# Expert pairs of two sorted batches spread over all attention cycles, with their fetches, row products, scatters and small loads moved

### What does this kernel compute?

```python
h = _layernorm(x) * (1 + ca) + sa
x = x + ga * attn(h)
h = _layernorm(x) * (1 + cb) + sb
x = x + gb * ffn(h)

# attn
attn = softmax((q @ k^T) * SCALE / TEMPERATURE * alpha + beta) * gamma      # 16 heads, 1024 x 1024
enhanced_v = v * (1.0 + ka)
out = (attn @ enhanced_v) @ Wproj + bproj

# ffn
t = (x @ W_in + b_in).reshape(B * S, -1)
probs = softmax(t @ W_gate + b_gate)
topv, topi = top_k(probs, 2); topv = topv / sum(topv)
route = zeros_like(probs).at[arange, topi].set(topv)
mid = relu(einsum('nd,edh->neh', t, W1) + b1)        # 8 experts, 128 -> 512
eout = einsum('neh,ehd->ned', mid, W2) + b2          # 512 -> 128
out = einsum('ne,ned->nd', route, eout) @ W_out + b_out
```

### Which lines change?

The pairs of batches 0 and 1 start 40 cycles after their batch's attention, 15 in 16 cycles, where before they started at 38, 5 in 4 cycles; a batch's 60 pairs so cover 64 cycles where they covered 48, and from cycle 104 on only single cycles are without a pair. Batch 2 still has two a cycle, from cycle 232 on where it was 230. The fetch of the second weights stands one cycle after the down product that closes the block before last, where it stood two after it (or two cycles before the block's first pair, if that is later). The row products move one cycle back. The scatters go two a cycle for eight cycles, where they went three a cycle for six. Of 37 small loads 21 are issued behind the copy of the first unit's maxima. The shares keep one buffer a batch, and the closing step of the fourth batch's first half stands three cycles later.

```diff
--- before.py
+++ after.py
@@ -55,7 +55,7 @@
 NS = SORTED * SBLOCKS
 BLOCKS = NS + (HALVES - FIRST_DENSE) * E
 UPS = BLOCKS * CH
-SORT = dict(count=18, rank=20, slots=21, scatter=25, up=38)
+SORT = dict(count=18, rank=20, slots=21, scatter=25, up=40)
 X1S = 5
 GBUFS = 6
 ADD_AFTER = 4
@@ -80,7 +80,7 @@
 
 UP_AT = []
 for b in range(SORTED):
-    pairs, cycles = (5, 4) if b < SORTED - 1 else (2, 1)
+    pairs, cycles = (15, 16) if b < SORTED - 1 else (2, 1)
     UP_AT += [batch_start(b) + SORT["up"] + cycles * i // pairs for i in range(SBLOCKS * CH)]
 UP_AT += [UP_AT[-1] + 1 + i for i in range(UPS - len(UP_AT))]
 FIRST_LATE = sum(c < CYCLES for c in UP_AT)
@@ -103,9 +103,8 @@
 
 
 def w2_cycle(n):
-    if n % SBLOCKS < 2 or not is_sorted(n):
-        return UP_AT[CH * n] - 2
-    return UP_AT[CH * n - 5] + 5
+    at = UP_AT[CH * n] - 2
+    return at if n < 2 or not is_sorted(n) else max(at, DOWN_AT[CH * n - 5] + 1)
 
 
 def turn_cycle(n):
@@ -113,7 +112,7 @@
 
 
 def row_cycle(n):
-    return DOWN_AT[CH * n + CH - 1] + 1
+    return DOWN_AT[CH * n + CH - 1] + 2
 
 
 def combine_start(b):
@@ -162,7 +161,7 @@
     for name in names:
         EXTRA[half_start(h) + stage(h)[name]].append(("p_" + name, h))
     if h >= FIRST_DENSE:
-        EXTRA[dense_end(h) + 1].append(("fin", h))
+        EXTRA[dense_end(h) + (1 if h == HALVES - 1 else 4)].append(("fin", h))
 for b in range(SORTED):
     EXTRA[batch_start(b) + SORT["rank"]].append(("p_rank", b))
 
@@ -306,7 +305,7 @@
         cnt4 = sb("cnt4", [P, E, CH])
         slot_f = sb("slot_f", [P, COLS]); slots = sb("slots", [P, 2, COLS], I32)
         found_f = sb("found_f", [P, SBLOCKS]); wrow = sb("wrow", [P, 2, SBLOCKS], I32)
-        shares = sb("shares", [P, 2, COLS])
+        shares = sb("shares", [P, SORTED, COLS])
         qk_scale = sb("qk_scale", [P, 2]); signal = sb("signal", [P, 1])
 
         stats = sb("stats", [P, B * NT, 6]); mv = sb("mv", [P, B * NT, 2]); rstd = sb("rstd", [P, B * NT])
@@ -416,6 +415,7 @@
             loads.append((brows[i:E * (CH + 1):CH + 1, :], a["L0_ffn_b1"][:, P * i:P * (i + 1)]))
         loads.append((brows[CH:E * (CH + 1):CH + 1, :], a["L0_ffn_b2"]))
         LOADED = 16 * len(loads)
+        AHEAD = 16
 
 
         def split_cycle(e):
@@ -437,8 +437,8 @@
 
             for b in range(SORTED):
                 i = c - batch_start(b) - SORT["scatter"]
-                if 0 <= 3 * i < COLS:
-                    return b, range(3 * i, min(3 * i + 3, COLS))
+                if 0 <= 2 * i < COLS:
+                    return b, range(2 * i, 2 * i + 2)
             return None, ()
 
         def combine_step(c, delay=0):
@@ -536,7 +536,7 @@
             for w in range(1, 3):
                 load_group(w)
             sp.wait_ge(sig("blocks_zero"), 3)
-            for dst, src in loads:
+            for dst, src in loads[:AHEAD]:
                 sp.dma_start(dst, src).then_inc(sig("loaded"), 16)
 
             for c in range(-LEAD, LAST):
@@ -563,6 +563,9 @@
                         sp.dma_start(vfac[:, b:b + 1], fac_dram[b * H:(b + 1) * H, :].rearrange("h (d o) -> (h d) o", o=1)).then_inc(sig("fac_loaded"), 16)
                 if c % PER == PER - 2 and 0 <= (c + 2) // PER < UNITS:
                     max_rows((c + 2) // PER)
+                if c == -2:
+                    for dst, src in loads[AHEAD:]:
+                        sp.dma_start(dst, src).then_inc(sig("loaded"), 16)
                 for e in range(E):
                     if c == split_cycle(e):
                         if e >= 2:
@@ -606,7 +609,7 @@
                         if done:
                             sp.wait_ge(sig("combined"), HT * (h + 1))
                     else:
-                        done = c == dense_end(h) + 2
+                        done = c == dense_end(h) + (2 if h == HALVES - 1 else 5)
                         if done:
                             sp.wait_ge(sig("y_ready"), h - FIRST_DENSE + 1)
                     if done:
@@ -1232,7 +1235,7 @@
                     dve.wait_ge(sig("routed"), h + 1)
                     ch.wait()
                     ch.link(tt(g0[:, :, :], route[:, :, :], (first, other)[k], ALU.mult))
-                    ch.did(red(shares[:, h // 2 % 2, NT * k + HT * (h % 2):NT * k + HT * (h % 2 + 1)], g0[:, :, :], X, ALU.add))
+                    ch.did(red(shares[:, h // 2, NT * k + HT * (h % 2):NT * k + HT * (h % 2 + 1)], g0[:, :, :], X, ALU.add))
 
             def take_ranks(b):
                 to = a_bank(("p_rank", b))
@@ -1295,7 +1298,7 @@
                 if k == 1:
                     dve.wait_ge(sig("half_combined"), NT * b + t + 1)
                 dve.wait_ge(sig(f"got{i % GBUFS}"), 16 * (i // GBUFS + 1))
-                stt(at, got[:, i % GBUFS, :], shares[:, b % 2, NT * k + t:NT * k + t + 1], at, ALU.mult, ALU.add).then_inc(sig("combined" if k else "half_combined"), 1)
+                stt(at, got[:, i % GBUFS, :], shares[:, b, NT * k + t:NT * k + t + 1], at, ALU.mult, ALU.add).then_inc(sig("combined" if k else "half_combined"), 1)
 
             def weigh(n):
                 dve.wait_ge(sig(f"route_loaded{n % 2}"), 16 * (n // 2 + 1))
```

### Where does the old version spend its time?

One profiled execution on the slowest core, in us unless ns is written; L12 is line 12 of the kernel. 1 busy time (PEld: TensorE's weight loads), 2 busy tenths in 40 slices (PEclk: granted clock), 3 DMA queues, 4 the chain that ended last, 5 costly groups with the idle time before them and its releaser, 6 DMA issues.

```text
span 1165.8 us, 20448 instructions
## 1 busy us (share of the span) xinstructions
PE 992.8 (85%) x6660; PEld 508.5 (44%) x6660; DVE 838.3 (72%) x1655; ACT 822.3 (71%) x1627; POOL 613.0 (53%) x1002
## 2 busy tenths in 40 slices
PE   4558899888988999888988988889887888878996
PEld 3223333323333344445543444455433445566675
DVE  6847788899999887667789886676888560027754
ACT  2048778677777788777877787777786677756774
POOL 3713476310003466666657776666467877826422
PEclk9559999999999999999999999999999999999998
DMA  3514656641111234544534534543325254465763
GB/s 120 154 42 141 211 196 212 201 127 31 52 49 59 91 113 146 149 120 121 140 99 115 156 113 138 155 128 115 110 88 168 90 164 129 133 211 178 225 210 107
DMA packets 102336, 154.77 MB, mean 133 GB/s; under 512 B 16524, under 2 KB 65480, under 8 KB 102232
## 3 DMA queue, kind: packets, MB, share of 16 engines
q1 hardware_dynamic: 86200, 99.61, 28.4%
q0 software_dynamic: 16032, 53.86, 15.2%
HBM read 108.36 MB, written 44.54 MB: 131 GB/s over the span
## 4 chain that ended last, share of the span: by engine, by line
PE 45%; DVE 17%; DMA 11%; ACT 10%; issue 7%; POOL 7%; SPq 1%; POOLq 0%; ACTq 0%; DVEq 0%
PE ps L669 13%; DVE mxp L1079 12%; PE ps L684 12%; DMA w<-w_dram,wrow 8%; ACT probs L934 5%; PE ps L648 5%; PE ps L650 3%; PE ps L649 3%; ACT mid L934 2%; POOL mid_lo L1443 1%; PE ps L917 1%; PE ps L815 1%; POOL xs_dram L1506 1%; PE ps L674 1%; PE ps L764 1%
## 5 line engine op out<-in xcount | busy, mean ns | idle before, releaser
L1079 DVE TENSOR_REDUCE mxp<-ps 128x1 f32<-128x512 f32 x1024 | 655.5, 684 | 173.9 <-PE ps L669 168.5
L934 ACT ACTIVATE probs<-ps 128x512 f32<-128x512 f32 x1024 | 556.1, 595 | 187.6 <-PE ps L674 184.9
L669 PE MATMUL ps<-K,Q 24*128 24x512 f32 x1024 | 266.4, 511 | 108.4 <-DVE mxp L1079 33.1
L669 PEld LDWEIGHTS ps<-K,Q 24*128 24x128 f32 x1024 | 104.6, 188 | 401.7 <-DVE mxp L1079 323.6
L684 PE MATMUL ps<-probs,V 128*32 128x512 f32 x2048 | 278.7, 617 | 0.0
L674 PE MATMUL ps<-Q,K 32*128 32x512 f32 x1024 | 261.2, 503 | 0.3
L934 ACT ACTIVATE mid<-ps,w 128x256 f32<-128x256 f32 (+1 forms) x244 | 127.9, 532 | 23.2 <-PE ps L650 18.0
L1443 POOL TENSOR_TENSOR mid_lo<-mid,mid_hi 128x256 fp32r<-128x256 f32 x172 | 125.7, 731 | 13.8
L1311 DVE TENSOR_TENSOR mid_lo<-mid,mid_hi 128x512 fp32r<-128x512 f32 (+1 forms) x72 | 56.6, 786 | 104.6 <-ACT mid L934 104.5
L1442 POOL CAST mid_hi<-mid 128x256 fp32r<-128x256 f32 x172 | 68.9, 401 | 95.6 <-ACT mid L934 95.0
L648 PE MATMUL ps<-mid_hi,w 128*128 128x256 f32 (+1 forms) x244 | 80.5, 330 | 29.3 <-DMA w<-w_dram,wrow 22.3
(11 more groups left out here) (246 smaller groups left out, 1310.7 us busy)
## 6 DMA issues: line engine op xcount, KB each, us to landing
w<-w_dram SPq DMA_DIRECT2D x32, 516.0 KB, 4.1
K<-k_dram SPq DMA_DIRECT2D x128, 96.0 KB
w_dram<-w SPq DMA_DIRECT2D x16, 512.0 KB, 4.0
o_dram<-oT SPq DMA_DIRECT2D x32, 256.0 KB, 2.3
Q<-q_dram SPq DMA_DIRECT2D x128, 48.0 KB
xs<-xs_dram SPq DMA_DIRECT2D x45, 128.0 KB, 2.9
es_dram<-erow SPq DMA_DIRECT2D x45, 128.0 KB
w_raw<-in_L_ffn_W SPq DMA_DIRECT2D x16, 256.0 KB, 4.3
```

The source lines that it names most:

```text
L669: mm(a_bank(("max", c, k, i)), Q[wm % BUFS][s, P * nt:P * (nt + 1)], K[wm % BUFS][s, HALF * mh:HALF * (mh + 1)], start=True, stop=True).th ...
L934: return act_fn(dst, b_bank(key)[part, cols] if src is None else src(b_bank(key)), func, **kw).then_inc(sig("b_drained"), 1)
L1079: red(mxp[:, wm % 2, i // 2, i % 2, 2 * k + j:2 * k + j + 1], a_bank(("max", c, k, j)), X, ALU.max).then_inc(sig("a_drained"), 1)
```

### How fast was the old version?

| what | value |
| --- | --- |
| median of 3 runs | 1164.26 us (1162.12 to 1170.2) |
| profiled execution | 1167.51 us, span 1165.8 us |
| busy: PE, DVE, ACT, POOL | 992.8, 838.3, 822.3, 613.0 us |
| chain that ended last | PE 45%, DVE 17%, DMA 11%, ACT 10%, issue 7%, POOL 7% |
| 412 to 601 us, pairs of batch 0 | PE 167.87, DVE 140.16, ACT 149.32, POOL 120.09 us busy of 189 |
| 601 to 650 us, no pairs | PE 44.51, DVE 45.09, ACT 36.66, POOL 32.57 us busy of 49 |
| 650 to 849 us, pairs of batch 1 | PE 176.78, DVE 154.26, ACT 156.25, POOL 130.45 us busy of 199 |
| 849 to 895 us, no pairs | PE 41.28, DVE 40.92, ACT 33.95, POOL 32.46 us busy of 46 |
| 895 to 1022 us, pairs of batch 2 | PE 106.33, DVE 39.94, ACT 87.46, POOL 100.03 us busy of 127 |
| filler matmul (L917) | 423 ns x256 records, two a filler |
| fetched weights | 4.0/4.1/5.6 us to landing (least, median, most) |

### Did it help?

Change in run time: -0.96%.

| what | before | changed |
| --- | --- | --- |
| median of 20 runs | 1168.06 us (1162.12 to 1175.41) | 1155.07 us (1149.83 to 1167.98) |
| ratio to before, 95% interval | | 0.9904 (0.9878 to 0.993) |
| profiled execution, span | 1167.51, 1165.8 us | 1165.19, 1163.5 us |
| mean granted clock in it | 0.953 | 0.940 |

The kernel became about 1% faster, 11 us by the ratio, where 36 had been forecast.

A forecast was written before the change was run, and what follows sets the result against it. The prediction took TensorE to bound cycles with pairs and VectorE those without. From 1164 us it took 10 (start), 18 (middle) and 10 (third batch), added 2 for sliding pairs: 1128 us, between 1110 and 1146.

The forecast's parts named there:

- the start: Before the first exponentials: 21 small loads issued behind the copy of the row maxima let it go earlier, saving 10 us.
- spreading the pairs: Middle cycles: at 15/16 pair a cycle, 128 cycles save 0.16 us each, 20 us, counted as 18.
- earlier weight fetches: Third batch: second-product fetch one cycle earlier cuts TensorE's 15.1 us of waits between 890 and 1030 us, saving 10 us.
- pairs that slide behind the attention: After the attention: everything starts two cycles later, so four pairs slide there, losing 2 us.
- the forecast pace: Middle cycles with 15/16 pair: TensorE needs 3.18 us busy, at 89% 3.57 us a cycle; VectorE about 3.0.
- The 2 us taken off 20: Middle cycles: the 20 us saving was counted as 18, since all engines are now near their limits.
- 0.43 us a cycle: Cycles without pairs: filler time taken off TensorE's busy time when pricing a pair at 0.89 us.
- The feared way to the other side: All 128 cycles: VectorE and TensorE alternate on three banks, staying at 3.9 us, +22 us, near 1168 us; slower 0.03.

### Why was the prediction wrong?

The forecast was 1128 us: 10 us from the start, 18 from spreading the pairs, 10 from earlier weight fetches, 2 lost to pairs that slide behind the attention. Measured was 1155.07 us, 27 us above that; against the kernel before it is a ratio of 0.9904, a gain of about 11 us.

**The main cause: GpSimd, which no term of the sum priced.** The change takes away the cycles free of pairs, and with them the place where GpSimd did its scatters and most of its row fetches. A scatter holds it about 1.3 us from start to start (597.33 to 598.64 us in the trace), so in a cycle of 3.6 us two of them and a pair's split (1.1 us) just fit (3.66 us), and with a weight fetch (1.3 us) they do not: such cycles took 4.93 and 6.03 us on GpSimd. The row fetches of batch 1 fell into cycles with two pairs, where GpSimd was busy for 43.68 of 54 us already and then for 55.30 of 70. The splits come late, ScalarE waits for them (32.0 us in all, 5.2 before), and TensorE waits for ScalarE.

The proof is by taking GpSimd's work away. With 12 of 16 scatters of two batches left out, cycles 152 to 165 went from 62.6 to 50.0 us and 216 to 229 from 57.3 to 49.8, with the same matmuls, and the kernel took 1143.39 us. With the row fetches and additions of one batch moved behind the attention, all work kept, cycles 232 to 254 went from 134.1 to 112.0 us, and the kernel took 1142.63 us. With both it took 1128.58 us. In profiled executions, the gains over the kernel before were then 9.3 us at the start, 21.5 us in cycles 104 to 231 and 8.0 us in 232 to 254, with 2.6 us lost behind cycle 255, next to the forecast 10, 18, 10 and 2. The changed kernel itself had 9.1, 1.4, -12.8 and +0.9 us, in an execution 10 us above its median. Cycles 0 to 103, ahead of the spread pairs, lost 1.8 us in the kernel with both edits and gained 3.8 us in the changed kernel, with 25.0 and 13.0 us at half clock in them for 17.9 before.

Not all of the lost time is GpSimd's. Cycles 152 to 165 had no pairs before and took 43.7 us; with pairs at the forecast pace they take 50.0, so 6.3 of the 18.9 us that they grew by were planned, and so were 5.7 of the 13.0 us of cycles 216 to 229.

Row fetches beside single pairs did no harm: those of batch 0 moved from cycles 158 to 172 to cycles 174 to 190, where cycles 168 to 215 took 172.3 us, 3.59 each.

**The failed step: the gain of 18 us from spreading the pairs, "I count 18, since all engines are now near their limits".** Cycles 104 to 231 gained 1.4 us in the profiled executions. The 2 us taken off 20 were a guess in place of a look at the fourth engine. TensorE, VectorE and ScalarE were worked out a cycle; GpSimd, at 53% of the span, was not. What had to be asked is what it did in the 28 cycles that were to get pairs. The trace before had the answer: from 604 to 648 us it was busy 30.50 of 44 us without a single pair, with scatters 1.27 us apart.

**Right: the pace of a full cycle.** Forecast were 3.57 us a cycle with TensorE at 89% of its time. Measured were 3.57 (171.3 us for 48 cycles) and 3.59 (172.3 for 48), with TensorE busy for 147.02 of 165 us, 89%; with few scatters, 14 cycles took 50.0 us, 3.57 each. One reading under it was off without harm: 0.43 us a cycle was taken off for the filler matmul, but that is one of a filler's two records, and from 601 to 650 us the fillers kept TensorE busy for 8.84 us in 16 cycles, 0.55 each. The feared way to the other side, TensorE and VectorE alternating on three banks at 3.9 us in every cycle, did not occur; the 28 cycles that took 4.5 and 4.1 us did so behind GpSimd.

**Right: the start, with 21 small loads issued behind the first copy of the maxima.** Forecast 10 us; cycle 0 starts 9.1 us earlier. With the loads alone moved the kernel took 1154.62 us for 1163.95, and the gain was still whole at cycle 255 (1007.4 for 1016.7 us). That part alone measures what the whole change does, so the rest of the change netted nothing that can be told from noise.

**A second step that failed: 10 us saved by fetching the second weights one cycle earlier.** The step read 15.1 us of TensorE's waits from 890 to 1030 us as time; 11.7 of them lie in cycles 232 to 254. Those went, to 2.0 us, but in the changed kernel these cycles took 134.1 us for 121.3, as batch 1's row fetches now fell into them. In the kernel with late row fetches, putting the fetch back one cycle brought TensorE's waits there from 1.4 to 8.6 us and left those cycles at 111.9 us for 112.0; other waits had filled the place. It cost 9.2 us in total by the medians and 5 by the ratios, behind the attention, where waits of 7.05 and 4.71 us appeared. What shortened cycles 232 to 254 from 121.3 to 112.0 us there was not separated: four pairs fewer and less time at half clock (6.8 for 20.5 us) both may belong to it.

**The four pairs that slid behind the attention** were priced at 2 us lost; from cycle 255 on the kernel needed 148.2 us for 149.1, so nothing is seen in the change itself; with late row fetches, which add work there, it needed 151.9.

**The clock made the loss larger.** It fell to half after stalls: TensorE stood still 2.40 us before 620.24 us and the granted clock was 1.2 GHz from 620.1 us for 17.1 us. From 100 us to the start of cycle 255 the changed kernel spent 75.1 us at half clock, the kernel before 30.7. The Trainium skill's page "TensorE: Matmul & The Clock Gate", section "HAM oscillation — how this bites in real kernels", describes a kernel in which waits of TensorE let its clock drop, so that the work after them starts slow. The trace agrees in that; the waits of that section are of 3 to 5 us and for DMAs, and the one here was 2.40 us, for ScalarE.

The clock is no cause of its own here: with few scatters both scatter stretches ran at full clock, with late row fetches the time at half clock from 244 to 254 was 6.8 us for 30.7. How much it adds is seen where the same instructions ran in two kernels. With late row fetches TensorE stood still for 2.41 us at the same place, and the start of cycle 152 to that of 164 took 47.54 us for 47.95; but the clock was then at half for 3.4 us and not 17.1, and all 14 cycles took 56.7 us for 62.6. So of the 12.6 us above the planned 50.0 in the changed kernel some 6 are the clock's and some 7 are waits behind GpSimd. This share differs from one execution to the next: cycles 216 to 229 took 57.3, 57.3 and 58.7 us in three kernels that run the same instructions there, with 10.2, 3.4 and 13.7 us at half clock.

**Left open.** What the spreading is worth in total: with the pairs where they were the kernel took 1159.45 us, but with two scatters a cycle their last rows then came 5.0 us late, so this is no clean comparison, and its interval overlaps that of the change. The row products one cycle later and the closing step three cycles later were not tried apart.

### What carries over to other kernels?

Before filling the idle slots of the busiest engines, list what every other engine does in those slots; a free cycle of TensorE may be the place in which GpSimd has time for its DMAs. Price an indirect DMA by the time from start to start on its issuing engine (1.3 us here), and add up one cycle of each engine, not its share of the span. Where a spread schedule moves a batch's end, follow what hangs on that end, as the row fetches did here, to the place where it now lands. A sum of waits for one thing is a gain only if no other wait stands behind it.

### What did the runs show of the hardware that was not expected?

- Scatters issued back to back on GpSimd start 1.27 us apart, though each shows 0.97 us of busy time; the other 0.30 us is named "issue". The Trainium skill's page "DMA: Bandwidth & Descriptors", section "SWDGE vs HWDGE vs iDMA", says that descriptors of DMAs issued from GpSimd are written by its own software; that GpSimd is held for each DMA agrees with it.
- The time at half clock after a stall was not set by the stall: 17.1 us after one of 2.40 us, though TensorE had no gap in its work for those 17 us, and 3.4 us after one of 2.41 us at the same instruction in the kernel with late row fetches. After a wait of 4.62 us for sorted rows it was also 17.1 us.
- The stretches at full clock repeat exactly: cycles 104 to 151 took 171.3 us in the changed kernel, with few scatters, with late row fetches and with both. The executions of one kernel differ with the clock: of those of the changed kernel, the shortest (1149.83 us) had a mean granted clock of 0.957 and the longest (1167.98 us) 0.936.
